# Moving the first image's main attention strips behind the next step's first score group

### Which function is being tuned?

```python
def attn(x):                                  # x: (64, 196, 192)
    q, k, v = (split_heads(x @ W.T + b) for W, b in ((Wq, bq), (Wk, bk), (Wv, bv)))
    score = sigmoid(einsum('bhif,bhjf->bhij', q, k) / sqrt(192) + bias)
    return merge_heads(einsum('bhij,bhjf->bihf', score, v)) @ Wo.T + bo

h = patches(x) @ Wp.T + bp
h = layernorm(h + attn(h))
h = layernorm(h + soft_moe(h))                # norms, dispatch and combine softmax, 64 experts
```

### What was edited?

In steps that are followed by another step of both kinds, the block `attend_main(p, 0)` is no longer issued in front of `tok_main`. It is issued in the next step, after that step's score group (0, 0) and directly in front of `attend_main(p, 1)`. The last two steps keep it at their end. Only TensorE's order changes; the waits inside the blocks are as they were.

```diff
                 scores(p, 0, 0)
                 if not first:
+                    if next_too:
+                        attend_main(prv(p), 0)
                     attend_main(prv(p), 1)
                     attend_rest(prv(p))
                 scores(p, 0, 1)
...
                 scores(p, 1, 2)
-                attend_main(p, 0)
+                if not second_too:
+                    attend_main(p, 0)
                 if second_too:
                     tok_main(nxt(ahead), 0)
                     tok_main(nxt(ahead), 1)
```

### What does the profiler show before the change?

How to read it: one execution, slowest core, us unless ns; L and a number is a source line. 1 busy time by engine, 2 the same in 40 slices (tenths; PEclk the granted TensorE clock), 3 DMA queues, 4 the chain that set the end, 5 groups by cost and what they waited for, 6 DMA issues and landing times.

```text
span 1228.3 us, 32121 instructions
## 1 busy us (share of the span) xinstructions
PE 1177.7 (96%) x12430; PEld 802.9 (65%) x12430; DVE 489.8 (40%) x1685; ACT 687.8 (56%) x1232; POOL 96.8 (8%) x236
## 2 busy tenths in 40 slices
PE   7899999999999999999999999998999899998996
PEld 4566667666666667666666676675666466666764
DVE  1134322433243323432343224347888322222665
ACT  1455545555555555555555455568999633332576
POOL 1000000000000000000000000000000111110663
PEclk8899999999999999999999999998999999999998
DMA  5112111221112111211121111016561599998796
GB/s 188 41 51 89 59 49 49 67 80 49 49 59 88 49 49 52 95 49 49 49 88 59 49 49 59 11 51 201 209 212 50 215 422 421 421 421 324 215 275 202
DMA packets 50605, 161.68 MB, mean 132 GB/s; under 512 B 6038, under 2 KB 28480, under 8 KB 38400
## 3 DMA queue, kind: packets, MB, share of 16 engines
q1 hardware_dynamic: 32960, 148.27, 33.0%
q10 hardware_dynamic: 17600, 12.78, 3.3%
HBM read 138.61 MB, written 22.41 MB: 131 GB/s over the span
## 4 chain that ended last, share of the span: by engine, by line
PE 79%; ACT 11%; issue 3%; DMA 3%; ACTq 2%; SPq 1%; DVE 1%; POOL 0%; DVEq 0%; POOLq 0%
PE psum L534 13%; PE psum L461 11%; PE psum L550 7%; PE psum L478 6%; PE psum L471 6%; PE psum L778 4%; ACT arena L1036 4%; PE psum L482 4%; PE psum L515 4%; PE psum L590 3%; PE psum L565 3%; PE psum L752 3%; DMA arena<-in_w 2%; PE psum L594 2%; PE psum L520 2%
## 5 line engine op out<-in xcount | busy, mean ns | idle before, releaser
L845 ACT ACTIVATE arena<-psum,arena 98x784 f32<-98x784 f32 x384 | 329.9, 912 | 273.7 <-PE psum L534 273.7
L534 PE MATMUL psum<-arena 32*98 32x196 f32 x3072 | 177.5, 344 | 6.4 <-ACT arena L845 6.4
L1152 DVE TENSOR_TENSOR arena<-psum,arena 98x384 f32<-98x384 f32 x64 | 32.7, 553 | 371.7 <-PE psum L594 371.7
L534 PEld LDWEIGHTS psum<-arena 32*98 32x98 f32 x3072 | 114.8, 159 | 66.4 <-issue 56.7
L461 PE MATMUL psum<-arena 128*128 128x392 f32 x384 | 135.6, 501 | 1.0 <-DVE arena L1136 1.0
L461 PEld LDWEIGHTS psum<-arena 128*128 128x128 f32 x384 | 70.4, 190 | 56.1 <-issue 9.3
L550 PE MATMUL psum<-arena 98*32 98x196 f32 x2048 | 98.4, 331 | 0.0
L1136 DVE TENSOR_SCALAR arena<-psum,arena 64x392 f32<-64x392 f32 x64 | 43.4, 678 | 103.0 <-PE psum L482 102.5
L550 PEld LDWEIGHTS psum<-arena 98*32 98x32 f32 x2048 | 60.0, 109 | 30.6 <-issue 16.2
L478 PE MATMUL psum<-arena 128*128 128x392 f32 x192 | 73.4, 518 | 5.9 <-DVE arena L1128 5.9
L471 PE MATMUL psum<-arena 128*64 128x196 f32 x768 | 72.5, 338 | 0.7 <-ACT arena L852 0.7
(11 more groups left out here) (126 smaller groups left out, 1744.0 us busy)
## 6 DMA issues: line engine op xcount, KB each, us to landing
arena<-in_w SPq DMA_DIRECT2D x64, 1152.0 KB, 14.8
arena<-in_x SPq DMA_DIRECT2D x31, 1176.0 KB, 5.2
arena<-residual_rows SPq DMA_DIRECT2D x64, 294.0 KB
residual_rows<-arena SPq DMA_DIRECT2D x32, 294.0 KB
out<-arena ACTq DMA_DIRECT2D x32, 294.0 KB
slot_outputs<-arena ACTq DMA_DIRECT2D x32, 96.0 KB, 7.2
arena<-slot_outputs SPq DMA_DIRECT2D x64, 48.0 KB, 3.9
arena<-in_x SPq DMA_DIRECT2D x2, 588.0 KB, 4.5
```

Source lines behind the costliest of these rows:

```text
L534: last = mm(ps_sc[0:TP, c, t * NTOK:(t + 1) * NTOK], k_s[rows, cols(i, t)], qm[p.par][g][rows, i * NTOK:(i + 1) * NTOK], start=True, stop= ...
L845: fn(dst.rearrange("p a t n -> p a (t n)"), ps_sc[0:TP, strips, 0:TWO], ACT.Sigmoid, bias=abias, scale=float(D) ** -0.5).then_inc(sig_done, 1)
```

### How long did it take before?

| | before |
|---|---|
| median of 3 runs | 1241.46 us |
| profiled execution, its own time | 1230.05 us |
| its span in the profile | 1228.3 us |
| PE busy | 1177.7 us (96%) |
| ACT busy | 687.8 us (56%) |
| DVE busy | 489.8 us (40%) |
| sigmoids, L845 | 384, mean 912 ns |
| main strips, L550 | 2048 matmul instructions, 98.4 us |

### Faster or slower?

The kernel now needs 1.0% more time.

| | before | after |
|---|---|---|
| median | 1232.86 us (9 runs) | 1247.41 us (9 runs) |
| lowest to highest | 1231.12 to 1241.86 | 1241.63 to 1253.53 |
| profiled execution, span | 1228.3 us | 1251.7 us |
| mean granted clock in it | 0.988 | 0.969 |

The ratio is 1.0103 with a 95% interval of 1.0074 to 1.0133: about 1% slower, 13 us.

The account below looks back on a forecast made before the run. The prediction took the attention stage as bound by TensorE, busy from 50 to 775 us at full clock. A loss of 0.35 - 0.11 = 0.24 us in 30 steps, 7 us, on 1241.5 gave 1248.5 us, range 1241 to 1254.

Parts of the forecast that it names:

- The wait: Attention stage: the patch embedding starts at 426.04 instead of 425.69, behind VectorE's read of the q2/k2 bank; 0.35 us lost a step.
- The joint: Attention stage: the main-strip block takes 1.36 us when attention follows, 1.47 when the embedding follows; 0.11 us back a step.
- The later sigmoids: Attention stage: the first score group's sigmoid starts a block later, ends near 410.6, before the next group at 411.4; no cost.
- The sum: Attention stage: 0.35 - 0.11 = 0.24 us lost in each of 30 steps, 7 us in all.
- The other stages stay as they are.: Outside the attention stage: nothing changes, so no time is added or saved there.
- The rival named in the prediction: Attention stage: bank free in time, only 30 x 0.11 = 3 us less, 1238 us; no chance of its own given.

Follow-up runs that it names:

- a third kernel: The changed kernel with two dummy 128-column matmuls between the last score group and the embedding; four comparable runs took 1244.0 to 1251.59 us, ratio 1.0157 to the kernel before.

### Why was the prediction right on the wait, and short by the clock?

The main cause of the measured loss is the wait of the patch embedding for VectorE. Without the block of main strips in front of it, the embedding stands at the bank while VectorE still reads q2 out of it. That costs 0.40 us a step, the joined strips give back 0.14, and 30 steps make 7.7 us of the 13 to 15 us measured. With the bank freed early in both orders, so that neither waits, the changed order was faster by 0.14 us a step (25.88 against 26.01). The second cause lies outside the blocks that were moved: in the mixture stage TensorE's clock stood at half for about 41 us instead of 7.

The forecast was 1248.5 us, slower, and the median came out at 1247.41 us. That agreement to 1 us is luck: the kernel before stood at 1241.46 us when the forecast was made and at 1232.86 with more runs, 8.6 us lower, and the loss was forecast 7.5 us too small (7 against 14.5), and the two errors nearly cancel.

- **The wait, forecast at 0.35 us a step.** It measured 0.36 and 0.44 in two neighbouring steps, 0.05 more on average. The method holds: read from the trace when the reader of the bank ends, and compare with the moment at which the writer would arrive. VectorE ended at 430.92 and TensorE started at 431.06. The forecast took 0.05 us from one to the other, and the rows show 0.06 and 0.14.
- **The joint, forecast to give back 0.11 us.** It gave 0.14: 2.69 us for the joined strips against 1.47 + 1.36.
- **The later sigmoids, forecast to cost nothing.** This was right. The forecast had the sigmoids of a step's first score group end 0.8 us ahead of the next group. They run from 412.52 to 414.24, and the next group starts at 415.05, directly behind the attention block that began at 413.60. No score group of the steady steps waits for a sigmoid, and the two kernels with the bank freed early, in which the changed order was the faster one, leave no room for such a cost.
- **The sum, forecast at 0.24 us a step and 7 us.** It measured 0.257 and 7.7 us. It is closer than its terms, because the wait was taken 0.05 us too small and the joint 0.03.
- **"The other stages stay as they are."** This step failed, and with it the size: 7 us forecast against 14.5 us between the medians (12.7 us by the ratio: 0.0103 x 1232.86). The mixture stage lost 12.1 us more in the profiled execution. TensorE's granted clock fell to 0.50 behind a wait of 2.11 us there. In the trace of before it stood there for about 7 us, in that of the changed kernel for about 41, although from 868 us on TensorE was busy for 8.00 of every 8 us. The Trainium skill, TensorE: Matmul & The Clock Gate, section Part 1: The HAM clock gate, states that the gate sets the rate by how busy TensorE has been recently, half when idle and full when busy. The traces agree on the two levels (0.50 and 1.00) and that this fall comes behind idle time; they differ on the return, since the clock stayed at 0.50 with TensorE busy for tens of microseconds.
- **What ties it to that gap.** With dummy matmuls in the gap, the clock stayed at 1.00 there and all 24 runs had a mean of 0.986 to 0.992. The kernel before then took 1228.07 us and the changed one 1237.50, 9.4 us apart: the 7.7 us of the wait and, in the traces, 1.7 us from about 3.4 us of half clock at the end of the attention stage. Four of five traces of the changed order have that short stretch, and none of three of the old one; why was not tried.
- **What stays open** is why the half clock in the mixture stage lasts longer with the change. Of the 12 comparable runs of the changed kernel none had a mean clock over 0.982; of the kernel before, 20 of 26 had 0.983 or more. It is not the small gaps of the attention stage: with these filled with work the clock was still 0.974 to 0.983. Nor is a long stretch confined to the new order: the old order with the bank freed early had 0.979 in three of four runs and, in its trace, 27 us at half. The moment at which the gap falls is a candidate. In the traces the stretch lasted 7, 27 and 34 us where the clock fell 2.4, 0.9 and 0.3 us after TensorE had resumed work (the kernel before, and the old and the new order with the bank freed early), and 41, 41 and 181 us where it had fallen by then (the changed kernel twice, and with its wait filled). That is one trace or two of each kernel, and the moment was not varied by itself. The same section of the Trainium skill states that the number of slow matmuls at a kernel's start varies from run to run; here the mean clock varies too within one kernel, between 0.970 and 0.988 for the kernel before.

The rival named in the prediction, a bank free in time so that only the joint is left, did not occur: the embedding waited in all 30 steps.

### What carries over to other kernels?

A block of work that stands between the last read of a bank and the next write to it is doing a job even if nothing names it as a wait. Before moving it, take the reader's end from the trace and compare it with the writer's new start; here that gave 0.35 us a step where 0.40 was measured. On an engine that is busy without a break, this wait and what the joints give back are the whole effect in that stage. But a change of well under 1% can be nearly doubled or hidden by a clock that falls at a gap elsewhere, so compare granted clocks before believing a difference, and fill such a gap first: here that alone made the kernel before 0.5% faster and cut its spread from 18 to 3 us.

### What did the runs show of the hardware?

- Behind an idle time of 2.11 us TensorE stayed at 1.2 GHz for about 41 us in the changed kernel, busy without a break for most of it; behind the same gap it was about 7 us in the kernel before and about 181 us in one execution of a third kernel. At half clock a pair of images of the mixture stage takes 6.26 us instead of 3.92.
- Alternating between 128-row and 64-row matmuls was dear here. With the same 18 instructions the projection block took 4.84 us with five switches of form and 3.68 us with one, and the whole kernel 3.1% more. A wait of TensorE on its own earlier matmul also came earlier in that block, and how much of the 1.16 us is the switches', that wait's or the weight loads' was not separated.
- The embedding held TensorE for 4.06 us behind matmuls that also have 128 x 128 weights, and for 4.16 us behind the narrower ones of the scores or the main strips.
